# Position attention: row sums by TensorE, ScalarE and an adding transfer, and the last value products on GpSimd

## What was changed

`rr` and its buffer go. x3 is no longer a tensor of its own but the first rows of `rows_all`, so the stage ahead writes it there, and this stage loads it from there. TensorE starts each pair's accumulation with an identity product that brings in x3 from `x_back`; ScalarE copies the sum to `ha`; and GpSimd issues one transfer a turn that adds `ha` (128 partitions, 8 rows of 256 each) to the rows in HBM. VectorE's adds go. GpSimd makes the value products of the last sequence too, in the ring of three buffers, so there are 16 units a turn and the buffer number runs on over the turns. The second moments move ahead of the scores of sequence 3.

```diff
     ORDER = {
-        "vector": (("front", 0), ("scores", 0), ("add", 0), ("scores", 1), ("add", 1), ("scores", 2), ("add", 2),
-            ("scores", 3), ("add", 3), ("less_max", 0), ("scores", 4), ("scores", 5), ("moments", 0), ("scores", 6),
-            ("probabilities", 0), ("scores", 7), ("less_max", 1), ("values", 0), ("values", 1), ("values", 2),
-            ("probabilities", 1), ("values", 3), ("last_products", 0), ("values", 4), ("values", 5), ("values", 6),
-            ("values", 7)),
+        "vector": (("front", 0), ("scores", 0), ("scores", 1), ("scores", 2), ("moments", 0), ("scores", 3),
+            ("less_max", 0), ("scores", 4), ("scores", 5), ("scores", 6), ("probabilities", 0), ("scores", 7),
+            ("less_max", 1), ("values", 0), ("values", 1), ("values", 2), ("probabilities", 1), ("values", 3),
+            ("values", 4), ("values", 5), ("values", 6), ("values", 7)),
...
-        "pool": (("products", 0), ("products", 1), ("products", 2), ("front", 0), ("products", 3), ("products", 4),
+        "pool": (("products", 0), ("products", 1), ("products", 2), ("front", 0), ("sum", 0), ("products", 3), ("products", 4),
             ("products", 5), ("products", 6), ("products", 7), ("tail", 0), ("products", 8), ("products", 9),
-            ("products", 10), ("products", 11), ("products", 12), ("products", 13), ("products", 14)),
+            ("products", 10), ("products", 11), ("products", 12), ("products", 13), ("products", 14),
+            ("products", 15)),
...
             def turn(j, parity, has_tail, has_front):            # sync: loads and stores
                 if has_tail:
-                    store_sum(j - 1)
+                    sp.wait_ge(p_ready.sem, p_ready.at(j - 1, NP2 - 1))
                     sp.dma_start(x_back[:], at_positions(x3, j)).then_inc(xb_in.sem, 16)
...
+                def residual(p):                                  # tensor, ahead of pair p's transposes
+                    if p == 0:
+                        pe.wait_ge(xb_in.sem, xb_in.at(j))
+                    pe.wait_ge(p_read.sem, p_read.at(j, p - 2))
+                    pe.matmul(p_bank[p % 2][:, :], eye[:, :],
+                              x_back[:, 2 * p:2 * p + 2, :].rearrange("p t d -> p (t d)"), start=True, stop=False)
...
-                                           start=(k == 0), stop=(k == DC - 1))
+                                           start=False, stop=(k == DC - 1 and s % 2 == 1))
...
+                def copy_sum(p):                                  # scalar, behind the copy of turned pair p + 1
+                    if p == 0 and j:
+                        act.wait_ge(sum_out.sem, sum_out.at(j - 1))
+                    act.wait_ge(p_ready.sem, p_ready.at(j, p))
+                    act.activation(ha[:, 2 * p:2 * p + 2, :].rearrange("p t d -> p (t d)"), p_bank[p % 2][:, :],
+                                   ACT.Copy).then_inc(p_read.sem, 1)
...
-            def add_residual(j, p):                               # vector
-                hp = slice(2 * p, 2 * p + 2)
...
-                dve.tensor_tensor(ha[:, hp, :], p_bank[p % 2][:, :].rearrange("p (t d) -> p t d", t=2),
-                                  x_back[:, hp, :], ALU.add).then_inc(p_read.sem, 1)
-                dve.drain()
-                ins = dve.tensor_tensor(rr[:, hp, :], ha[:, hp, :], x_back[:, hp, :], ALU.add)
...
-                def last_products(_):
-                    dve.drain()
-                    for r in range(R):
-                        value_products(dve, prod_last, qkv[parity], N - 1, r)
...
             def second_moments(j):
-                dve.drain()
+                dve.wait_ge(p_read.sem, p_read.at(j, NP2 - 1))
                 moments(1, ha)
...
+            def add_sum(j):                                       # gpsimd
+                pool.wait_ge(p_read.sem, p_read.at(j, NP2 - 1))
+                pool.dma_start(at_positions(x3, j), ha[:], accum_op=ALU.add).then_inc(sum_out.sem, 16)
...
-                        pool, prod[:, u % BUFS], qkv[parity], s, r)
+                        pool, prod[:, (j * UNITS + u) % BUFS], qkv[parity], s, r)
...
+            def tail(j):
+                add_sum(j)
+                inverse_std(j, 1)
...
-    x3 = scratch("x3", [N, S, D])
+    x3 = rows_all[0:T, :].rearrange("(n s) d -> n s d", n=N)
```

More of the change, by code:

```diff
@@ L1160, in _, with position_attention @@
                         normalise(i, 4 * c + t)
-def position_attention(nc, x3, ln1_w, ln1_b, ln2_w, ln2_b, w_qkv, w_proj, w_router, ident, resid, xn, logits):
+def position_attention(nc, x3, ln1_w, ln1_b, ln2_w, ln2_b, w_qkv, w_proj, w_router, ident, xn, logits):
     KV, R, HD = 8, 2, 16
@@ L1177, in position_attention @@
     GROUPS = ((0, 4), (4, 8))
-    UNITS = 2 * N - 1
+    UNITS = 2 * N
     ORDER = {
-        "vector": (("front", 0), ("scores", 0), ("add", 0), ("scores", 1), ("add", 1), ("scores", 2), ("add", 2),
-            ("scores", 3), ("add", 3), ("less_max", 0), ("scores", 4), ("scores", 5), ("moments", 0), ("scores", 6),
-            ("probabilities", 0), ("scores", 7), ("less_max", 1), ("values", 0), ("values", 1), ("values", 2),
-            ("probabilities", 1), ("values", 3), ("last_products", 0), ("values", 4), ("values", 5), ("values", 6),
-            ("values", 7)),
+        "vector": (("front", 0), ("scores", 0), ("scores", 1), ("scores", 2), ("moments", 0), ("scores", 3),
+            ("less_max", 0), ("scores", 4), ("scores", 5), ("scores", 6), ("probabilities", 0), ("scores", 7),
+            ("less_max", 1), ("values", 0), ("values", 1), ("values", 2), ("probabilities", 1), ("values", 3),
+            ("values", 4), ("values", 5), ("values", 6), ("values", 7)),
         "scalar": (("front", 0), ("copies", 0), ("exponentials", 0), ("copies", 1), ("copies", 2),
             ("exponentials", 1), ("tail", 0), ("copies", 3), ("turned", 0)),
-        "pool": (("products", 0), ("products", 1), ("products", 2), ("front", 0), ("products", 3), ("products", 4),
+        "pool": (("products", 0), ("products", 1), ("products", 2), ("front", 0), ("sum", 0), ("products", 3), ("products", 4),
             ("products", 5), ("products", 6), ("products", 7), ("tail", 0), ("products", 8), ("products", 9),
-            ("products", 10), ("products", 11), ("products", 12), ("products", 13), ("products", 14)),
+            ("products", 10), ("products", 11), ("products", 12), ("products", 13), ("products", 14),
+            ("products", 15)),
         "tensor": (("front", 0), ("tail", 0), ("project", 0)),
     }
-    OF_NEXT, OF_LAST = ("front", "copies"), ("tail", "add", "moments")
+    OF_NEXT, OF_LAST = ("front", "copies"), ("tail", "sum", "moments")
     BUFS = 3
-    assert UNITS % BUFS == 0
     with ExitStack() as ctx:
@@ L1223, in position_attention @@
         prod = sb("prod", [P, BUFS, R, N, KV, HD])
-        prod_last = sb("prod_last", [P, R, N, KV, HD])
         sc = sb("sc", [P, N * R, N, KV])
@@ L1234, in position_attention @@
         ha = sb("ha", [P, N, D])
-        rr = sb("rr", [P, N, D])
         n2 = sb("n2", [P, N, D])
@@ L1266, in position_attention @@
         p_read = sig("p_read", NP2, 2)
-        rr_done = sig("rr_done", 1)
         n2_done = sig("n2_done", NP2, 1)
@@ L1272, in position_attention @@
         l_copied = sig("l_copied", 1, 1)
-        rr_out = sig("rr_out", 1, 1, 16)
+        sum_out = sig("sum_out", 1, 0, 16)
         xn_out = sig("xn_out", 1, 1, 16)
@@ L1316, in _ @@
                 sp.dma_start(dst, src).then_inc(consts.sem, 16)
-            for s in (rr_out, xn_out, lg_out):
+            for s in (xn_out, lg_out):
                 sp.sem_inc(s.sem, s.start)
@@ L1328, in front @@
                 load_front(1)
-            def store_sum(j):
-                sp.wait_ge(rr_done.sem, rr_done.at(j))
-                sp.dma_start(at_positions(resid, j), rr[:]).then_inc(rr_out.sem, 16)
             def store_tail(j):
@@ L1350, in tail @@
             def tail(j):
-                store_sum(j)
                 store_tail(j)
             turns(sp, turn, front, tail)
-            for s in (rr_out, xn_out, lg_out):
+            for s in (sum_out, xn_out, lg_out):
                 sp.wait_ge(s.sem, s.at(NT - 1))
@@ L1365, in _, with turned @@
             pe.sem_inc(l_ready.sem, l_ready.start)
-            def turned(src, ready, copied, j, products):
+            def turned(src, ready, copied, j, products, before=None):
                 def turn_pair(p):
@@ L1378, in turned @@
                     if p < NP2:
+                        if before:
+                            before(p)
                         source_wait(j, ready, p)
@@ L1419, in turn @@
             def turn(j, parity, has_tail, has_front):
+                def residual(p):
[4 more added lines that the diff above has]
+                              x_back[:, 2 * p:2 * p + 2, :].rearrange("p t d -> p (t d)"), start=True, stop=False)
                 def products(p):
```

(52 more changed lines are left out.)

## The computation

```python
ln1 = _ln(hidden_states, ln1_weight, ln1_bias)
qkv = (ln1 @ qkv_weight.T).reshape(S, B, N_KV, (Q_PER_KV + 2) * HEAD_DIM)
...
attn = softmax(where(causal, einsum('sbhd,tbhd->bhst', q, k) / sqrt(HEAD_DIM), NEG))
attn_out = jnp.einsum('bhst,tbhd->sbhd', attn, v).reshape(S, B, H)
hidden_after_attn = hidden_states + attn_out @ proj_weight.T
x = _ln(hidden_after_attn, ln2_weight, ln2_bias).reshape(-1, H)
...                     # mixture of experts on x gives moe
return hidden_after_attn + moe.reshape(S, B, H)
# and outside:
x = _layernorm(x + _L1_ffn_ref(x, ...), axis=-1)
```

## The kernel as it stood

| what | us |
| --- | --- |
| median of 3 runs | 3400.24 (3400.02 to 3404.78) |
| the profiled execution's own time | 3405.21 |
| its span | 3403.3 |
| first and last product on GpSimd in this stage | 1772.6 and 2201.5 from the span's start |
| busy in 1884 to 1939, one turn: VectorE | 52.34 of 55 |
| GpSimd, ScalarE, TensorE in the same stretch | 44.71, 23.57, 39.51 |
| in it, VectorE's adds to `ha` (L1601 x4) and to `rr` (L1604 x4) | 2.7 and 5.3 |
| in it, VectorE's products of the last sequence (L1304 x2) | 4.0 |
| its sums over `prod_last` (L1584 x2) | 3.7 |
| last second moments ready on VectorE | 2220.6 |

### Profiler output for the unedited kernel

One profiled execution on the slowest core, in us unless ns is written; L12 is line 12 of the kernel. 1 busy time (PEld: TensorE's weight loads), 2 busy tenths in 40 slices (PEclk: granted clock), 3 DMA queues, 4 the chain that ended last, 5 costly groups with the idle time before them and its releaser, 6 DMA issues. The chain is left out here.

```text
span 3403.3 us, 48188 instructions
## 1 busy us (share of the span) xinstructions
PE 2856.3 (84%) x17348; PEld 1885.1 (55%) x17348; DVE 2519.6 (74%) x4858; ACT 1355.5 (40%) x2077; POOL 1442.0 (42%) x1568
## 2 busy tenths in 40 slices
PE   5888888769999999999946777534899999999992
PEld 2445544424444444444414555423798999989992
DVE  4887888778888888888629999948666666666664
ACT  2454444236666666666633444210212121121223
POOL 0232333312332432343338787703455555555534
PEclk8998999879999999999977777655899999999996
DMA  2222232274454444554121222130333343333226
GB/s 84 99 99 99 99 110 101 87 167 71 88 102 77 94 98 70 102 95 76 35 66 55 69 81 75 51 90 32 70 71 57 58 72 68 61 57 71 47 33 212
DMA packets 205408, 276.66 MB, mean 81 GB/s; under 512 B 39441, under 2 KB 162834, under 8 KB 201746
## 3 DMA queue, kind: packets, MB, share of 16 engines
q1 hardware_dynamic: 174450, 230.96, 26.3%
q0 software_dynamic: 30720, 42.62, 8.1%
HBM read 164.11 MB, written 109.40 MB: 80 GB/s over the span
## 5 line engine op out<-in xcount | busy, mean ns | idle before, releaser
L1009 DVE TENSOR_REDUCE b_cmax<-b_ring 128x1 f32<-128x512 f32 (+3 forms) x1216 | 736.0, 657 | 133.5 <-PE b_ring L894 70.7
L989 ACT ACTIVATE b_pt<-b_s 128x1024 f32<-128x1024 f32 (+3 forms) x768 | 604.1, 811 | 359.0 <-PE b_s L937 279.5
L2205 ACT ACTIVATE e_hid<-e_h 128x512 f32<-128x512 f32 x320 | 191.7, 599 | 755.4 <-PE e_h L2163 721.0
L894 PE MATMUL b_ring<-b_aug_k,b_aug_q 108*128 108x512 bf16 (+3 forms) x1536 | 453.0, 332 | 14.6 <-DVE b_cmax L1009 12.2
L2122 POOL DMA_INDIRECT d_rows_all<-e_out,e_row x160 | 265.2, 1658 | 287.5 <-DVE e_out L2267 251.0
L937 PE MATMUL b_s<-b_aug_q,b_aug_k 111*128 111x512 bf16 (+3 forms) x1280 | 382.6, 317 | 1.2 <-ACT b_pt L989 0.9
L2177 PE MATMUL e_o<-e_w_high,e_hid_high 128*128 128x256 f32 x1280 | 362.4, 283 | 0.0
L2177 PE MATMUL e_o<-e_w_low,e_hid_high 128*128 128x256 f32 x1280 | 362.0, 283 | 0.0
L2177 PE MATMUL e_o<-e_w_high,e_hid_low 128*128 128x256 f32 x1280 | 359.1, 281 | 0.0
L1116 POOL TENSOR_SCALAR_AFFINE_SELECT b_pt<-b_pt 128x512 f32<-128x512 f32 x256 | 162.4, 635 | 446.2 <-ACT b_pt L989 446.2
L956 PE MATMUL b_av<-b_pt,b_v 128*32 128x512 f32 (+3 forms) x3072 | 327.3, 498 | 2.6 <-POOL b_pt L1116 2.6
(11 more groups left out here) (240 smaller groups left out, 5714.2 us busy)
## 6 DMA issues: line engine op xcount, KB each, us to landing
d_split<-a_parts SPq DMA_DIRECT2D x64, 384.0 KB, 2.6
b_aug_q<-d_split SPq DMA_DIRECT2D x192, 128.0 KB, 4.2
b_aug_k<-d_split SPq DMA_DIRECT2D x192, 128.0 KB, 6.9
d_v<-a_vs SPq DMA_DIRECT2D x8, 2048.0 KB, 6.3
b_v<-d_v SPq DMA_DIRECT2D x16, 1024.0 KB, 10.2
e_w_full<-in_w SPq DMA_DIRECT2D x16, 1024.0 KB, 5.7
a_xt<-in_xT SPq DMA_DIRECT2D x8, 1024.0 KB, 7.2
a_xs<-in_x SPq DMA_DIRECT2D x8, 1024.0 KB, 5.5
```

The source lines that it names most:

```text
L894: mm = pe.matmul(own, q[0:SCORE_ROWS, hd, t * P:t * P + P], k[0:SCORE_ROWS, hd, 512 * kc:512 * kc + n_keys], start=n_keys > P, stop=not di ...
L989: act.activation(pt[:, k % 3, 2 * pair:2 * pair + 2, 0:n], s_bank[pair][:, :, 0:n], ACT.Exp).then_inc(exp_done.sem, 1)
L1009: dve.tensor_reduce(cmax[:, g, h0:h0 + heads, t, kc], by_head, AX.X, ALU.max).then_inc(ring_read.sem, 1)
L2205: act.activation(hid[:, n % HID, :], h_bank[n % H_BANKS][:, :], ACT.Gelu).then_inc(gelu_done.sem, 1)
```

## On the chip

New time over old: 1.0065, so slower.

The kernel got slower: 3425.23 us (median, 3422.20 to 3427.33), against 3401.24 us for the kernel before in the same series. The ratio is 1.0065, with a 95% interval of 1.0052 to 1.0078. The forecast was 3378 us.

The account below looks back on a forecast made before the run. GpSimd was taken to set the turn: 4.2 + 1.0 + 1.4 + 2.0 - 3.9 - 1.7 = 3.0 us saved a turn, 21 us over seven, plus 2 to 3 at the end, giving 3378 us, range 3364 to 3402.

Parts of the forecast that it names:

- VectorE would no longer set the turn: Position attention: the change takes about 13.5 us a turn from VectorE, leaving some 42 us; GpSimd sets the turn instead.
- The two waits at the turn's start would fall from 7.3 to 3.1 us, and that for the probabilities by 1 us: GpSimd's queue: sums of the last values start once their products are there, saving 4.2 us; the probabilities wait saves 1.0.
- The products would run alone: GpSimd without VectorE's adds or last products beside it: scores gain 1.4 us, value products 2.0, against 3.9 for two more.
- The issue would cost 1.7 us: GpSimd's path: issuing the adding transfer costs the 1.66 us of an indirect issue, each turn.
- The four identity matmuls and four ScalarE copies a turn fit into idle time: ScalarE is busy 23.57 us of 55.: TensorE and ScalarE, each turn: the added matmuls and copies fit into idle time; no term for them in the sum.
- The end of the stage would gain 2 to 3 us, since one ScalarE copy replaces two adds.: End of position attention: one ScalarE copy replaces two adds ahead of the last moments, some 2 to 3 us saved.
- The way to the slower side: Adding transfer's issue grows with its 1024 rows, holding GpSimd over 9 us: about 3439 us; slower by over 0.2%: 0.09.

## Review

### Why the prediction was wrong

The main cause of the measured outcome: the sum of the row, `ha`, is complete 9.2 us after the last values, and the adding transfer stands on GpSimd, now the engine that sets the turn, at a place where it has to wait for it. GpSimd's wait for it is 3.3 to 4.2 us in five turns and 7.9 in the last, and the transfer issued there is followed by a 1.8 us loss to a held subtraction on VectorE. Issued after the score products instead, with nothing else changed, the same kernel took 3381.32 us against 3425.23, and a turn 52.15 us against 57.6.

**VectorE would no longer set the turn.** Right. It was busy 48.5 of 57.6 us, 8.8 of them in the held subtraction, and its idle time includes 3.9 us for `ha`; GpSimd's chain of work and waits makes up the 57.6 us. The forecast of some 42 us for VectorE does not follow from its own terms: 52.34 less 13.5 is 38.8. With the later issue, where the subtraction was not held, it was busy 41.7 us. The sum for the time did not use this number.

**The two waits at the turn's start would fall from 7.3 to 3.1 us, and that for the probabilities by 1 us.** Right in the main: 1.66 and 1.62 us are left, and 1.80 of 2.49, a fall of 0.7.

**The products would run alone.** Right in size. The value products of the last four sequences took 12.52 us, where 10.70 + 3.9 - 2.0 = 12.6 was forecast. The score products of five sequences took 13.59 + 4.64 = 18.2 us, where 17.86 was forecast. But a wait of 1.77 us opened inside them.

**The issue would cost 1.7 us.** It held GpSimd's queue for 1.06 us (1884.23 to 1885.29). Issued later it ran to its end before the next instruction, 1.6 to 1.8 us.

**"The four identity matmuls and four ScalarE copies a turn fit into idle time: ScalarE is busy 23.57 us of 55."** This step failed. A busy share says that an engine has room; it doesn't say when a result is ready. The additions had been moved from a place where GpSimd did not wait for them (in the next turn, between VectorE's sums, where TensorE waited for them 22.0 us in seven turns) into a chain of TensorE and ScalarE with two banks, 3.98 us a pair, and the sum of terms took the transfer as an issue alone, with no wait ahead of it. What the sum left out measured 26.8 us over the seven turns. With the identity products left out (x3 missing from the sum, and the wait for the bank behind the transposes) the wait was gone in all turns but the first and the last, a turn took 54.3 us and the kernel 3393.19 us.

**Not foreseen: the held subtraction.** VectorE's `tensor_tensor` of 128x256 took 8.77 us where the transfer was issued just ahead and GpSimd's products followed without a break, 1.20 us before, and 0.78 us with the transfer replaced by SyncE's plain store. The products waited in turn for a buffer that only the sums behind the subtraction could free. The Trainium skill, page "SBUF — State Buffer", section "Who interferes with whom", says that a VectorE instruction with two inputs in SBUF contends with GpSimd instructions that read SBUF, and that `tensor_reduce` never does on trn2. The trace agrees: beside the same row of products two reductions took 1.22 and 0.59 us, where 1.20 and 0.60 us stood before, and the subtraction, which has two inputs, grew.

**The end of the stage would gain 2 to 3 us, since one ScalarE copy replaces two adds.** Wrong for the same reason: the chain of pairs, and not the last copy, sets the end. From the last sums to the last second moments it took 9.5 us before (2211.1 to 2220.6) and 13.6 after (2221.6 to 2235.2), since only the first pair was projected before VectorE's sums ended, where two pairs had been before.

Together: 52.0 us a turn were forecast (55.0 - 3.0). To that the trace adds 3.3 to 4.2 us for `ha` and 1.8 for the buffer, which makes 57 to 58; and where both were taken away by the later issue, 52.15 us were measured. So the terms of the turn that were in the sum came out within 0.7 us each; the wait for `ha`, and behind it the wait for the buffer, were missing from it.

**The way to the slower side named the issue of 1024 rows, over 9 us.** It was not the way that the time took. A wait of that length exists: a drain behind the transfer held GpSimd 8.0 to 9.2 us, until the transfer had landed, and brought the kernel to 3471.87 us. But GpSimd's next instructions need not wait for it, and in the changed kernel they didn't.

**Which half did what.** With the last value products back on VectorE the changed kernel took 3420.17 us, 5 us less, which the intervals do not separate from no change. With the later issue in both, having them on VectorE cost 11 us (3392.50 against 3381.32). So the second half of the change is a gain that the first half's wait hid.

What stays open is what exactly holds the subtraction. The transfer issued just ahead is needed for it, and the run with the drain took away two candidates at once: the transfer in the background, and the products overlapping one another without a gap (they averaged 1880 to 2630 ns for 512 to 896 elements, but took 13.6 us for eight). The traces speak for the overlapping products. In the changed kernel the subtraction ended 3.6 to 5.5 us after the transfer had landed, and 0.3 us after GpSimd's row of products stopped. With the later issue VectorE's other subtraction, of 128x512, ran at 1953.68 us while the transfer was under way (1949.87 us to about 1958.7), and took 0.69 us. Why the products overlap behind the transfer is not shown.

### What to carry to other kernels

Before an instruction with a wait is put into the queue of the engine that sets the pace, work out when what it waits for is ready, by the chain of hand-overs and not by busy shares; then put it behind the work that doesn't need it. Here one entry moved in one queue was worth 44 us. When work moves off the busiest engine, look at who consumed its result, and at what the new chain's buffers (two banks here) force one behind the other. And giving the engine that sets the pace more to do can pay if it shortens what that engine waits for.

### What the runs showed of the hardware

An adding transfer of 1 MB in 1024 rows of 1 KB, issued by GpSimd, holds its queue for 1.0 to 1.9 us and lands 8.5 to 11.3 us after the issue began (SyncE's plain store of the same rows: 4.4 to 5.5 us). A drain behind it lasts 8.0 to 9.2 us, to 0.2 us after the landing, in all seven turns measured. The Trainium skill, page "DMA: Bandwidth & Descriptors", section "Anatomy of one DMA — SWDGE (gpsimd) path", gives 2.0 us plus bytes over 436e3; by that an estimate for this transfer is 4.4 us, and the measured 10.4 us is what counts here.

Where a GpSimd product started 0.6 us before the issuing instruction ahead of it had ended, the whole row of products behind it overlapped: eight of them averaged 1880 to 2630 ns in the trace but took 13.6 us together. Where the issue was followed by other small instructions, or by a drain, they stood one behind the other again. Beside the overlapping row VectorE's subtraction with two inputs took 8.7 to 8.8 us, beside the row that stood one behind the other 0.5 to 1.8 us.
